# Mixer of an adaLN block: the convolution of the x channels as one projection and three multiply-adds by channel

## The chip, the cores and the metric

The kernel runs on one core of a Trainium2 chip. The metric is the device time of one execution in microseconds (us); a time given for a kernel is the median of several executions. The engines are named as in the profile: PE (TensorE, matmul), DVE (VectorE), ACT (ScalarE), POOL (GpSimd), SP (SyncE, here only DMA issues). The profile is one recorded execution.

## The reference, cut to what matters

Two layers follow each other. Layer 0 is a Mamba-2 mixer and a mixture of experts whose contribution is zero for these inputs' capacity rule; layer 1 is attention and a second mixture of experts. Only the mixer's front is changed. For each of 8 sequences of 512 tokens (`h`, 128 features, after layer norm and modulation):

```
zxbcdt = h @ in_proj_w.T                      # z: 256, xBC: 512, dt: 4 channels
xBC = conv_general_dilated(xBC, conv_w, padding=[(3, 0)], feature_group_count=512)   # 4 taps, by channel
xBC = silu(xBC + conv_b)
xs, B, C = split(xBC, [256, 384])             # x: 256 channels, B: 128, C: 128
h_t = h_{t-1} * exp(dt_t * A) + dt_t * x_t B_t ;  y_t = h_t C_t + D x_t     # the recurrence, then gate, norm, out_proj
```

The convolution is causal and works channel by channel: `out[c, t] = sum over j of conv_w[j, c] * proj[c, t - 3 + j]`.

## The kernel before

The mixer runs over the 8 sequences; each is cut into 4 chunks of 128 tokens. All engines walk through the same list of slots `s`; in a slot `b = s // 4` is the sequence whose recurrence runs, `c = s % 4` the chunk, and `f = b + 1` the sequence whose **front** (projections and convolution) is computed beside it. I call the slots of a sequence slot 0 to slot 3. Each engine has one program in slot order and waits on semaphores; nothing is reordered at run time.

In a slot PE does, in this order: transposes of the x channels and the product of B and C of chunk `s` (L684, L685), the decay exponents (L691), the turning of the gated output of chunk `s - 2` (L699) and of other rows (L701, L705); in slot 2 the transposes that make `h` of the sequence after `f` (L720); in slot 0 half of the z projection (L646 to L648 with `wz`); a part of the front; the outputs of chunk `s - 1` (L740, L745, L748) and its state (L758); the rest of the front; the output projection of chunk `s - 2` (L773) and router logits (L776).

The convolution before is folded into the weights: `wc[j] = conv_w[j] * in_proj_w` for each of 4 taps, so that one block of 128 channels (`conv(f, c)`, one in each slot; 0 and 1 are x, 2 is B, 3 is C) is a sum over 4 taps of projections of shifted `h`. Each product is made of three matmuls of 512 columns (`split3`, lines L646 to L648: high and low parts), so a block has 12 and a sequence 48 of them. ACT evicts each block with Silu and bias (L411) in the slot's second half.

The front's results go through two PSUM banks in turn (`ring`): PE may fill a bank once ACT has evicted what stood in it two places earlier (`f_ev`). In slot 2 ACT also evicts `h` twice (L362, L363). In slot 1 ACT computes dt's softplus and decay (Exp, Ln, Exp: L351, L353, L402), each behind a table load of its own, and the Silu of L411 needs a fourth.

DVE does, in each slot: x times dt (L500, needs L684), a scan of the decays (L506), the carried part of the output (L512, needs L748), the masked product (L515), layer-norm rows (L536), sum, state and gate (L543, L548, L557), then after the output projection the residual (L580), logits (L584) and statistics. In slot 2 it also makes the layer norm statistics of the sequence two ahead (L566, L592, L601) and the low part of `h` (L625); slot 3 begins with L487, which needs POOL's L301. POOL takes small powers (L276, L281, L301) and, one in each of slots 1 to 3, a 128x512 step of the residual (L288, L291, L294). ACT's square sum of a gated chunk (L417) releases POOL's L281.

The first xmm of a sequence, L684 of slot 0, waits for the last eviction of that sequence's front (`wait(pe, "f_ev", ring["conv", b, 3] + 1)`), because it reads all four blocks `xc`.

## Time and profile before

| | us |
|---|---|
| median of 3 runs (641.12 to 645.06) | 642.77 |
| the profiled execution | 641.31 |
| its span, first to last instruction | 639.5 |
| start, until L684 of the first slot of the recurrence | 44.0 |
| one sequence of the mixer in steady state | 33.97 |
| PE busy over the span | 551.4 (86%) |
| DVE busy | 430.2 (67%) |
| ACT busy | 351.0 (55%) |
| POOL busy | 267.8 (42%) |

The mixer with a front beside it runs from 44 to about 276 us (seven sequences); the eighth has no front to feed, and attention and the experts follow. The conv matmuls stand in three groups of the page, L646, L647 and L648 with `wc`, 128 instructions each, one line of each block's split. A matmul's duration in the page overlaps with its neighbours' (busy mean 0.41 us where one starts every 0.23 us), so PE's time is read here from starts, not from busy sums.

### The profile page before, as it was taken

The page shows a single profiled execution, that of the slowest core. Times are in us where ns is not written, and L with a number is a line of the kernel's source. Part 1 is how long each engine was busy: PE and PEld are TensorE (multiplying, and loading weights), DVE is VectorE, ACT ScalarE, POOL GpSimd, SP SyncE. Part 2 cuts the span into 40 slices and gives each one's busy share as a digit, 9 for nine tenths or more (in the row PEclk, how much of TensorE's full clock was granted, in tenths as well). Part 3 has the DMA queues.
Part 4 walks back from the last instruction along what each step waited for, and adds up shares of the span by engine and source line. Part 5 has one row for each costly group of instructions (what it writes and reads, how often), then busy time and mean ns, then how long its engine had stood idle before and what let it go on. Part 6 is the DMA issues. An engine that isn't in the chain of part 4 may idle for free.

```text
span 639.5 us, 13885 instructions
## 1 busy us (share of the span) xinstructions
PE 551.4 (86%) x3521; PEld 458.6 (72%) x3521; DVE 430.2 (67%) x1631; ACT 351.0 (55%) x988; POOL 267.8 (42%) x323
## 2 busy tenths in 40 slices
PE   5779999999898989978689999983499999999593
PEld 3557777778787777767467777773499999999441
DVE  3543858576767757568568999997366666666267
ACT  4557484848485765634445655551266666656224
POOL 2211424041424242322102766667366666677333
PEclk9779999999999999989989999996699999999797
DMA  8399999990000000000054111111222222222383
GB/s 284 122 249 174 174 173 189 173 195 20 1 1 18 2 18 2 17 1 17 17 175 141 43 36 40 41 42 50 58 65 69 71 71 70 70 71 66 111 209 100
DMA packets 76003, 55.05 MB, mean 86 GB/s; under 512 B 10520, under 2 KB 68888, under 8 KB 75664
## 3 DMA queue, kind: packets, MB, share of 16 engines
q1 hardware_dynamic: 70352, 43.39, 34.1%
q0 software_dynamic: 4320, 8.99, 4.2%
q10 hardware_dynamic: 1248, 1.71, 0.7%
q8 instruction: 34, 0.56, 0.4%
q14 instruction: 49, 0.40, 0.2%
HBM read 40.88 MB, written 31.58 MB: 113 GB/s over the span
## 4 chain that ended last, share of the span: by engine, by line
PE 56%; issue 17%; DVE 16%; POOL 4%; DMA 4%; ACT 2%; ACTq 1%; DVEq 0%; SPq 0%; POOLq 0%
PE bank L1799 11%; PE bank L1817 10%; PE bank L646 3%; PE bank L748 3%; PE bank L1669 3%; PE bank L1685 3%; PE bank L648 3%; PE bank L647 3%; PE bank L745 2%; PE bank L1675 2%; POOL queue L1224 1%; DMA arena<-in_conv_w 1%; PE bank L740 1%; PE bank L1790 1%; PE bank L699 1%
## 5 line engine op out<-in xcount | busy, mean ns | idle before, releaser
L281 POOL TENSOR_TENSOR arena<-arena,half_neg 128x1 f32<-128x1 f32 x32 | 17.5, 548 | 195.5 <-ACT arena L417 195.5
L1264 POOL DMA_INDIRECT results<-arena x71 | 76.2, 1073 | 53.8 <-ACT arena L1363 49.4
L1799 PE MATMUL bank<-front,arena 128*128 128x128 f32 x568 | 77.9, 281 | 1.7 <-issue 0.8
L1817 PE MATMUL bank<-h_all,front 128*128 x568 | 75.2, 275 | 0.2 <-issue 0.2
L1224 POOL DMA_INDIRECT queue<-arena,pos x64 | 63.0, 984 | 29.0 <-issue 13.8
L1799 PEld LDWEIGHTS bank<-front,arena 128*128 128x128 f32 x568 | 70.6, 195 | 4.2 <-issue 3.4
L646 PE MATMUL bank<-h_hi,wc_hi 128*128 128x512 f32 x128 | 59.8, 467 | 13.5 <-ACT arena L411 12.2
L1817 PEld LDWEIGHTS bank<-h_all,front 128*128 128x128 f32 x568 | 69.1, 192 | 0.3 <-issue 0.3
L1582 DVE COPY arena<-arena 128x516 f32 x71 | 34.8, 490 | 43.6 <-PE bank L1799 34.8
L647 PE MATMUL bank<-h_hi,wc_lo 128*128 128x512 f32 x128 | 52.8, 412 | 0.0
L648 PE MATMUL bank<-h_lo,wc_hi 128*128 128x512 f32 x128 | 52.7, 412 | 0.0
L411 ACT ACTIVATE arena<-bank,arena 128x512 f32<-128x512 f32 x32 | 22.0, 687 | 55.7 <-PE bank L648 55.6
L1357 ACT ACTIVATE front<-bank 128x128 f32<-128x128 f32 x71 | 19.7, 277 | 54.3 <-PE bank L1790 54.3
L1595 DVE TENSOR_SCALAR front<-bank,arena 128x128 f32<-128x128 f32 x142 | 42.8, 342 | 4.6 <-PE bank L1799 4.5
L1685 PEld LDWEIGHTS bank<-front 128*128 128x128 f32 x256 | 34.1, 195 | 14.4 <-issue 13.9
L1378 ACT ACTIVATE front<-bank,arena 128x128 f32<-128x128 f32 x142 | 43.1, 353 | 1.4 <-PE bank L1799 1.4
L646 PEld LDWEIGHTS bank<-h_hi,wc_hi 128*128 128x128 f32 x128 | 25.6, 200 | 21.4 <-ACT arena L411 13.9
L512 DVE TENSOR_TENSOR arena<-bank,arena 128x256 f32<-128x256 f32 x24 | 10.2, 424 | 42.9 <-PE bank L748 42.9
L506 DVE TENSOR_TENSOR_SCAN arena<-bank,arena 128x512 f32<-128x512 f32 x32 | 38.9, 1214 | 0.2
L1363 ACT ACTIVATE arena<-arena 128x128 f32<-128x128 f32 x71 | 28.5, 402 | 16.1 <-DVE arena L1602 13.3
L1307 ACT ACTIVATE arena<-bank,nmx 128x512 f32<-128x512 f32 x32 | 22.1, 690 | 27.3 <-DVE nmx L1432 26.7
L748 PE MATMUL bank<-arena 128*128 128x64 f32 x256 | 35.6, 262 | 0.0
(265 smaller groups left out, 1457.8 us busy)
## 6 DMA issues: line engine op xcount, KB each, us to landing
queue<-in_pad_rows SPq DMA_DIRECT2D x8, 2178.0 KB, 33.1
arena<-queue SPq DMA_DIRECT2D x71, 66.0 KB, 1.8
rows<-mod_rows SPq DMA_DIRECT2D x8, 384.0 KB, 5.9
x_keep<-x SPq DMA_DIRECT2D x8, 256.0 KB, 2.0
arena<-in_w SPq DMA_DIRECT2D x1, 2048.0 KB, 9.1
h_all<-in_w SPq DMA_DIRECT2D x1, 2048.0 KB, 8.2
h_all<-results SPq DMA_DIRECT2D x8, 256.0 KB, 4.8
arena<-results SPq DMA_DIRECT2D x8, 256.0 KB, 5.2
```

The costliest lines, as they stand in the source:

```text
L506: v.tensor_tensor_scan(lt[:, s % 2, :], bank[3][:], ident4[:], 0.0, ALU.mult, ALU.add).then_inc(S["s_lt"], 1)
L646: t_.matmul(dst, l_hi, r_hi, start=first, stop=False)
L647: t_.matmul(dst, l_lo, r_hi, start=False, stop=False)
L648: return t_.matmul(dst, l_hi, r_lo, start=False, stop=last)
L748: mm = t_.matmul(bank[5][:, h * HD:h * HD + HD], mt[:, t % 2, h * P:h * P + P], xdt[:, t % 2, h * HD:h * HD + HD], start=False, stop=True, ...
L1224: pool.indirect_dma_start(k.queue, bass.IndirectOffsetOnAxis(ap=pos[:, s, i, c0 + j:c0 + j + 1], axis=0), row[:, s * NC + c0 + j, i, :], N ...
L1264: pool.indirect_dma_start(k.results, bass.IndirectOffsetOnAxis(ap=xg[:, c, D:D + 1].bitcast(I32), axis=0), yw[:, c, :], None).then_inc(S[f ...
L1378: ac.activation(ht[:, p, g * P:g * P + P], bank[2 + p][:, g * P:g * P + P], ACT.Relu, bias=wc[:, p, FF + g:FF + g + 1]).then_inc(S["ht_a"], 1)
L1595: v.tensor_scalar(ht[:, p, g * P:g * P + P], bank[6 + p][:, g * P:g * P + P], wc[:, p, FF + g:FF + g + 1], 0.0, ALU.add, ALU.max).then_inc ...
L1685: mm = t_.matmul(bank[6 + n % 2][:, 0:D], pt[:, n % 3, i * P:i * P + P], vv[:, s % 2, i, :], start=(i == 0), stop=(i == NC - 1))
L1799: mm = t_.matmul(bank[(2 if g < NG // 2 else 6) + p][:, g * P:g * P + P], wc[:, p, g * P:g * P + P], xt[:, p, :], start=True, stop=True)
L1817: mm = t_.matmul(bank[4 + p][:, 0:D], ht[:, p, g * P:g * P + P], w2[:, e, g, :], start=(g == 0), stop=(g == NG - 1))
```

## The change

For the two x blocks the taps are no longer in the matmul. PE makes the plain projection (`flat(f, i)`, three matmuls of 512 columns instead of twelve), ACT evicts it twice, once scaled by the last tap into `xc` and once as it is into `raw0` or `raw1` (behind three zero columns), DVE adds the other three taps as multiply-adds over shifted views of raw (`tap`), and ACT applies Silu in place (`silu`). B and C keep the folded form. The taps are brought onto partitions by 8 small matmuls at the start. The work of the front is put into other slots: both flats in slot 0, B in slots 1 and 2, C in slots 2 and 3; the six taps of a sequence stand two each in slots 1, 2 and 3. L684 of slot 0 waits for the Silus of both x blocks too.

```diff
-        wc_hi = sb("wc_hi", [P, NTAP, SEQ], F32R); wc_lo = sb("wc_lo", [P, NTAP, SEQ], F32R)
+        wc_hi = sb("wc_hi", [P, NTAP, DI], F32R); wc_lo = sb("wc_lo", [P, NTAP, DI], F32R); wx_hi = sb("wx_hi", [P, DI], F32R); wx_lo = sb("wx_lo", [P, DI], F32R)
+        flat_sb = sb("flat_sb", [P, 1032]); taps = sb("taps", [P, 2, NTAP])
...
-                for i in range(NC):
-                    ring["z", f, i] = len(ring)
+                for part in (("z", f, 0), ("z", f, 1), ("flat", f, 0), ("z", f, 2), ("z", f, 3), ("flat", f, 1)):
+                    ring[part] = len(ring)
...
-            act.dma_start(cw, a["conv_w"]).then_inc(S["w_in1"], 16)
+            act.dma_start(tap_rows, a["conv_w"][0:1, :, 0:DI]).then_inc(S["w_in1"], 16)
+            act.dma_start(cw, a["conv_w"][:, :, DI:]).then_inc(S["w_in1"], 16)
...
+            def flat_leaves(f, i):
+                n = ring["flat", f, i]
+                wait(act, "f_mm", n + 1)
...
+                ac.activation(xc[:, f % 2, i, :], bank[n % 2][:], ACT.Copy, scale=taps[:, i, NTAP - 1:NTAP])
+                wait(act, "s_tap", (NTAP - 1) * (2 * (f - 1) + i + 1))
+                ac.activation((raw0, raw1)[i][:, 3:3 + SEQ], bank[n % 2][:], ACT.Copy).then_inc(S["f_ev"], 1)
+
+            def silu(f, i):
+                wait(act, "s_tap", (NTAP - 1) * (2 * f + i + 1))
+                ac.activation(xc[:, f % 2, i, :], xc[:, f % 2, i, :], ACT.Silu, bias=conv_b[:, i:i + 1]).then_inc(S["x_tap"], 1)
...
                 if front and c == 1:
+                    flat_leaves(f, 1)
...
                 if front and c == 0:
+                    flat_leaves(f, 0)
                     z_leaves(f, 2)
                     z_leaves(f, 3)
...
-                if front:
+                if front and c == 2:
+                    silu(f, 0)
+                if front and c == 3:
+                    silu(f, 1)
+                if front and c >= 2:
                     n = ring["conv", f, c]
...
+            def tap(f, i, j):
...
+                v.scalar_tensor_tensor(out=xc[:, f % 2, i, :], in0=(raw0, raw1)[i][:, j:j + SEQ], scalar=taps[:, i, j:j + 1], in1=xc[:, f % 2, i, :],
+                                       op0=ALU.mult, op1=ALU.add).then_inc(S["s_tap"], 1)
...
+                if front and c:
+                    tap(f, *{1: (0, 2), 2: (0, 0), 3: (1, 1)}[c])
...
+                if front and c:
+                    tap(f, *{1: (0, 1), 2: (1, 2), 3: (1, 0)}[c])
...
                 if chunk(s):
                     wait(pe, "f_ev", ring["conv", b, 3] + 1)
+                    wait(pe, "x_tap", 2 * (b + 1))
...
-                if front and c:
-                    conv(f, c, (0, 1))
+                if front and c == 2:
+                    conv(f, 2, (3,))
...
+                        flat(f, 0)
                         z(f, 2)
                         z(f, 3)
...
-                if front:
-                    conv(f, c, (2, 3) if c else (0, 1, 2, 3))
+                if front and c == 0:
+                    flat(f, 1)
+                if front and c == 1:
+                    conv(f, 2, (0, 1, 2))
+                if front and c == 2:
+                    conv(f, 3, (0,))
+                if front and c == 3:
+                    conv(f, 3, (1, 2, 3))
```

How the rows of two engines move. First DVE in slot 3 of a sequence (the scan is the SCALAR_TENSOR_TENSOR of 128x512 with a bank; `da`, `da_bd` are the decays of the front; the last row is the residual). Before:

```order
L512 TENSOR_TENSOR arena<-bank,arena 128x256 [waits s_y2,s_ymm]
L515 TENSOR_TENSOR arena<-arena,bank 128x512 [waits s_lt]
L520 CAST da<-bank 48x127 [waits d_bd,o_w]
L523 SCALAR_TENSOR_TENSOR arena<-bank,arena 16x128 [waits o_w]
L525 TENSOR_TENSOR da<-bank,da 16x127 [waits d_hi]
L529 TENSOR_TENSOR da_bd<-da,arena 48x512 [waits set_pick,s_lmm,o_r]
L536 TENSOR_SCALAR arena<-x,arena 128x128 [waits s_amm,l2_rs]
L543 TENSOR_TENSOR arena<-arena,bank 128x256 [waits s_yz,s_y1]
L548 TENSOR_TENSOR arena<-arena,bank 128x256 [waits s_sd,s_smm]
L557 TENSOR_TENSOR arena<-arena 128x256 [waits s_y2,s_ss,s_amm]
L580 SCALAR_TENSOR_TENSOR x<-bank,arena,x 128x128 [waits res_x,s_rr,o_w]
```

and the changed kernel there, from behind the scan (L475 is a tap: the first of the two is tap 1 of block 1, the second tap 0 of block 1):

```order
L475 SCALAR_TENSOR_TENSOR arena<-arena 128x512 [waits s_tap,f_ev]
L556 TENSOR_TENSOR arena<-bank,arena 128x256 [waits s_y2,s_ymm]
L559 TENSOR_TENSOR arena<-arena,bank 128x512 [waits s_lt]
L564 CAST da<-bank 48x127 [waits d_bd,o_w]
L567 SCALAR_TENSOR_TENSOR arena<-bank,arena 16x128 [waits o_w]
L569 TENSOR_TENSOR da<-bank,da 16x127 [waits d_hi]
L573 TENSOR_TENSOR da_bd<-da,arena 48x512 [waits set_pick,s_lmm,o_r]
L580 TENSOR_SCALAR arena<-x,arena 128x128 [waits s_amm,l2_rs]
L587 TENSOR_TENSOR arena<-arena,bank 128x256 [waits s_yz,s_y1]
L592 TENSOR_TENSOR arena<-arena,bank 128x256 [waits s_sd,s_smm]
L601 TENSOR_TENSOR arena<-arena 128x256 [waits s_y2,s_ss,s_amm]
L475 SCALAR_TENSOR_TENSOR arena<-arena 128x512 [waits s_tap,f_ev]
```

The last tap of block 1 stands behind the whole of slot 3's recurrence; the residual (now L626) is the next row behind it. Second, ACT from the decays' exponential in slot 2 to the end of slot 3. Before, L411 is the Silu eviction of a block and L417 the square sum:

```order
L395 ACTIVATE arena<-arena 128x64 x3
L411 ACTIVATE arena<-bank,arena 128x512 [waits s_ymm,f_mm]
L417 ACTIVATE arena<-arena 128x257 [waits s_ss,s_rr,s_yz]
L373 ACTIVATE arena<-bank 128x256 [waits o_w,s_amm]
L383 ACTIVATE h_all<-bank,mod 128x128
L385 ACTIVATE h_next<-bank,mod 128x128
L411 ACTIVATE arena<-bank,arena 128x512 [waits s_ymm,f_mm]
L417 ACTIVATE arena<-arena 128x257 [waits s_ss,s_rr,s_yz]
```

and now (L353 is the Silu in place, L443 the Silu eviction, L449 the square sum, L400 the turned rows):

```order
L423 ACTIVATE arena<-arena 128x64 x3
L353 ACT_TABLE_LOAD
L353 ACTIVATE arena<-arena 128x512 [waits s_tap]
L443 ACTIVATE arena<-bank,arena 128x512 [waits s_ymm,f_mm]
L449 ACTIVATE arena<-arena 128x257 [waits s_ss,s_rr,s_yz]
L400 ACTIVATE arena<-bank 128x256 [waits o_w,s_amm]
L410 ACTIVATE h_all<-bank,mod 128x128
L412 ACTIVATE h_next<-bank,mod 128x128
L353 ACTIVATE arena<-arena 128x512 [waits s_tap]
L443 ACTIVATE arena<-bank,arena 128x512 [waits s_ymm,f_mm]
L449 ACTIVATE arena<-arena 128x257 [waits s_ss,s_rr,s_yz]
```

The Silu's table load moved from the end of slot 1 into slot 2, ahead of the square sum, and in each of slots 2 and 3 a Silu that waits for a tap stands ahead of the eviction.

## Rows read from the trace of the kernel before

**Rows 1.** Busy time by slot 2, 3, 0, 1 and their sum; us, then engines.
```profile
123.61:133.95 10.34, 7.92 (x50) 6.59 (x49) 6.25 (x26) 7.92 (x19) 3.27 (x5) 1.00 1.28 159
133.95:141.36 7.41, 7.33 (x44) 5.99 (x44) 6.84 (x22) 1.77 (x4) 3.90 (x6) 1.00 1.16 223
141.36:150.94 9.58, 9.01 (x59) 7.62 (x58) 6.03 (x20) 6.07 (x23) 2.11 (x3) 1.00 0.17 54
150.94:157.58 6.64, 6.64 (x45) 5.70 (x43) 4.67 (x16) 6.33 (x16) 1.10 (x2) 1.00 0.01 2
sum 33.97, PE 30.90 PEld 25.90 DVE 23.80 ACT 22.09 POOL 10.38; mean PE 7.72 PEld 6.47 DVE 5.95 ACT 5.52 POOL 2.59
```
**Rows 2.** Timeline of PE in slot 2: start us, us, what [idle before <-releaser].
```profile
127.09 0.50 PE L646 MATMUL bank<-h_hi,wc_hi 128*128 128x512 f32 x1 [1.39 <-ACT arena L411]
...
128.61 0.59 PE L740 MATMUL bank<-arena 128*128 128x256 f32 x2
...
133.95 0.29 PE L678 MATMUL bank<-ident,arena 128*48 128x128 f32 x1 [1.03 <-DVE lg L584]
```
**Rows 3.** Timeline of DVE in slots 2 and 3.
```profile
130.52 0.42 DVE L512 TENSOR_TENSOR arena<-bank,arena 128x256 f32<-128x256 f32 x1 [3.90 <-PE bank L748]
...
133.49 0.33 DVE L580 SCALAR_TENSOR_TENSOR x<-bank,arena,x 128x128 f32<-128x128 f32 x1
...
134.28 0.90 DVE L601 TENSOR_SCALAR arena<-arena 128x4 f32<-128x4 f32 x1
...
136.81 0.41 DVE L500 TENSOR_TENSOR arena<-bank,arena 128x256 f32<-128x256 f32 x1
...
138.75 0.42 DVE L512 TENSOR_TENSOR arena<-bank,arena 128x256 f32<-128x256 f32 x1 [0.41 <-PE bank L748]
...
142.28 0.42 DVE L557 TENSOR_TENSOR arena<-arena 128x256 f32<-128x256 f32 x1
```
**Rows 4.** Groups of instructions by line: xcount, then busy us, mean ns of one.
```profile
L515 DVE TENSOR_TENSOR arena<-arena,bank 128x512 f32<-128x512 f32 x32 | 21.8, 680 | 0.3
L411 ACT ACTIVATE arena<-bank,arena 128x512 f32<-128x512 f32 x32 | 22.0, 687 | 55.7 <-PE bank L648 55.6
L1299 ACT ACTIVATE front<-bank 128x512 f32<-128x512 f32 x32 | 19.1, 597 | 4.5 <-PE bank L1675 4.5
```
**Rows 5.** Timeline of ACT from slot 1's end, and in the next slot 1.
```profile
125.06 1.28 ACT L411 ACT_TABLE_LOAD   x1
...
127.34 0.77 ACT L362 ACTIVATE arena<-bank,mod 128x512 f32<-128x512 f32 x1
...
128.66 0.38 ACT L373 ACTIVATE arena<-bank 128x256 f32<-128x256 f32 x1
...
129.76 1.09 ACT L395 ACTIVATE arena<-arena 128x64 f32<-128x64 f32 x4
...
154.84 0.37 ACT L373 ACTIVATE arena<-bank 128x256 f32<-128x256 f32 x1
```
**Rows 6.** Timeline of POOL in slot 2.
```profile
133.55 0.55 POOL L281 TENSOR_TENSOR arena<-arena,half_neg 128x1 f32<-128x1 f32 x1 [3.17 <-ACT arena L417]
134.07 1.09 POOL L291 TENSOR_TENSOR arena<-arena,rows 128x512 f32<-128x512 f32 x1
135.26 1.02 POOL L301 TENSOR_TENSOR arena<-arena,half_neg 128x4 f32<-128x4 f32 x1
```
**Rows 7.** Timeline of DVE in slot 2 with no layer norm ahead (sixth recurrence).
```profile
234.83 0.35 DVE L580 SCALAR_TENSOR_TENSOR x<-bank,arena,x 128x128 f32<-128x128 f32 x1 [0.17 <-PE bank L776]
...
236.60 0.41 DVE L500 TENSOR_TENSOR arena<-bank,arena 128x256 f32<-128x256 f32 x1
```
**Rows 8.** Timeline of PE at the start: the first front.
```profile
34.65 0.80 PE L646 MATMUL bank<-h_hi,wc_hi 128*128 128x512 f32 x1 [4.26 <-ACT arena L411]
...
44.02 0.44 PE L684 MATMUL bank<-ident,arena 128*128 128x128 f32 x2 [0.78 <-ACT arena L411]
```
**Rows 9.** Timeline of PE behind the last front.
```profile
283.23 1.22 PE L773 MATMUL bank<-arena 128*128 128x128 f32 x4 [2.36 <-DVE arena L571]
```

More of the change, by code:

```diff
@@ L324, in z_leaves @@
                     wait(act, "w_mul", NTAP)
+                    wait(act, "w_lo", 2)
                 if f >= 2:
@@ L335, in body @@
                     ac.activation(wz_hi[:], wz[:], ACT.Copy).then_inc(S["w_hi"], 1)
+                    ac.activation(wx_hi[:], wx[:, 0:DI], ACT.Copy).then_inc(S["w_hi"], 1)
                     for j in range(NTAP):
@@ L656, in z, with flat, conv @@
                 split3(bank[n % 2][:, 0:DI + NH], h_hi[:, f % 2, at], h_lo[:, f % 2, at], wz_hi[:], wz_lo[:], True, True).then_inc(S["f_mm"], 1)
[L658 to L659 removed]
+            def flat(f, i):
+                n = ring["flat", f, i]
                 wait(pe, "f_ev", n - 1)
[L661 to L663 removed]
+                wait(pe, "w_lo", 2)
+                at = slice(i * P, i * P + P)
+                split3(bank[n % 2][:], wx_hi[:, at], wx_lo[:, at], h_hi[:, f % 2, 3:3 + SEQ], h_lo[:, f % 2, 3:3 + SEQ], True, True).then_inc(S["f_mm"], 1)
+            def conv(f, i, some):
+                n = ring["conv", f, i]
+                wait(pe, "f_ev", n - 1)
+                wait(pe, "w_lo", NTAP + 2)
+                at = slice((i - 2) * P, (i - 2) * P + P)
+                for j in some:
+                    mm = split3(bank[n % 2][:], wc_hi[:, j, at], wc_lo[:, j, at],
                                 h_hi[:, f % 2, j:j + SEQ], h_lo[:, f % 2, j:j + SEQ], j == 0, j == NTAP - 1)
[L665 removed]
+                if some[-1] == NTAP - 1:
                     mm.then_inc(S["f_mm"], 1)
@@ L711, in body @@
                     t_.matmul(bank[7][:, 400:416], cum_t[:, P - 1:P].broadcast_to([16, P]), ident[0:16, 0:16], start=True, stop=True).then_inc(S["o_w"], 1)
+                if s == -4:
+                    pe.wait_ge(S["w_in1"], 32)
+                    for i in range(2):
+                        for j in range(NTAP):
+                            mm = t_.matmul(bank[3][:, 32 + i * NTAP + j:33 + i * NTAP + j], tap_rows[:, j, i * P:i * P + P], ident[0:1, 0:1], start=True, stop=True)
+                    mm.then_inc(S["c_mm"], 1)
                 if front and c == 0:
```

50 lines of the change are left out of this document (31 added, 19 removed).

## The prediction, as put on record before the run

> **What bounds the kernel now.** I read three views of the profile, in this order: the busy times by stretch, then the timelines of PE, DVE, ACT and POOL over one steady sequence, then the groups of instructions for durations. The stretches are cut at L684, with which PE begins a slot; I call those times P2 (123.61), P3, P0 (141.36), P1 (150.94) and the next P2 (157.58). The reader should see first that a sequence takes 33.97 us with PE busy 30.90 of it, while DVE is busy 23.80 and ACT 22.09 [rows 1]. So PE leads, with three small stalls: 1.39 us in slot 2 on ACT's late L411, 1.03 us between slots 2 and 3 on DVE's L584 [rows 2], 0.40 in slot 0. DVE stands idle for 10.2 us a sequence, 3.9 of them in slot 2 [rows 3].
>
> But the second thing to see is that the engines hand each other one chain. In slot 2 DVE cannot go past L512 before PE's L748; from there it runs without a gap to the end of slot 3 [rows 3]. Before the change nothing at the head of slot 0 waits for that: L684 of slot 0 needs only the front's last eviction.
>
> **Part 1, matmuls removed.** Two blocks go from 12 to 3 matmuls: 18 fewer a sequence. Six of them stand between 127.09 and 128.61, so one costs 0.25 us [rows 2], and 18 cost about 4.4: slot 0 loses 6, slot 1 loses 3, slot 2 loses 6, slot 3 loses 3. If PE's stream were all that counts, a sequence would take 29.5 us.
>
> **Part 2, taps added on DVE.** Six multiply-adds of 128x512 a sequence. The trace has none of this kind; the nearest row is L515, two tensors of 128x512 in 0.68 [rows 4]. Bounds: 0.60 from start to start (the next instruction overlaps the end) and 0.75 with a scalar read by partition. I take 0.65 in a row and 0.74 to the end where somebody waits. That is 3.9 us; DVE's busy time becomes 27.7, still below 29.5.
>
> **Part 3, evictions.** A flat is evicted twice. A plain copy of 128x512 takes 0.597, one with an operand by partition 0.687 [rows 4]; from start to start 0.6. Slot 0 and slot 1 each get 1.2 us of ACT more, and slots 2 and 3 each a Silu of 0.65. The removed evictions (L411 of slots 0 and 1) give back 0.6 each.
>
> **Part 4, the chain that the new waits close.** This decides, so I walk it, with times behind P2.
> L740 starts 5.00 behind P2 [rows 1, 2]. Without the stall of 1.39 and with three matmuls fewer (0.75) it starts at 2.86, and L512 follows 1.91 later, as now [rows 2, 3]: 4.8. The first tap of slot 2 lies in the old 3.9 us wait and costs nothing; without that cover it would cost 0.65. From L512 to L580 takes 2.97 [rows 3], plus a tap: 8.4. From L580 to the next slot's L500 takes 3.32 [rows 3]: 11.7. There is a second way to that point: L487, just ahead of L500, needs POOL's L301, which is behind L281, which is behind ACT's square sum. ACT begins slot 2 when L720 ends, 2.1 behind P2; the `h` evictions take 1.32, the turned rows 1.10, L395 1.09 [rows 5], then the moved table load 1.28 [rows 5], Silu, eviction and square sum 1.75: 8.6. POOL needs 2.73 from L281 to the end of L301 [rows 6] and L487 another 0.5: 11.9, and some 0.3 more because ACT comes late out of slot 1 (below). I take 12.2.
> Slot 3: L500 to L512 takes 1.94, of which 0.41 is a wait that goes away [rows 3], so 1.53; a tap 0.65; L512 to the end of the gate L557 3.87 [rows 3]; the last tap 0.74. That is 19.0. Now ACT has to do the Silu of block 1 (0.65), the eviction of block C behind it in its queue (0.69), and two semaphores (0.1): P0 comes at 20.45, where it now comes at 17.75 [rows 1]. **+2.7 us.**
> Slot 0: six matmuls fewer and no wait for the gate give 9.58 - 1.5 - 0.4 = 7.7. But the third z block reuses the bank of flat 0, whose two evictions start only after it: ACT ends them about 0.95 after PE is ready. 8.6: **-1.0**.
> Slot 1: PE would need 6.64 - 0.7 = 5.9. ACT, however, has flat 1's evictions ahead of the Exp and Ln loads. The turned rows of slot 1 begin now at 154.84, 3.9 behind P1 [rows 1, 5]; 1.2 later they begin at 5.1 and end at 6.3, while PE's L773, which reads them, is ready at 5.3. PE waits 1.0: 6.85, **+0.2**.
> The sum is 20.45 + 8.6 + 6.85 = 35.9, **+1.9 us a sequence**. PE then idles from about 15.3 to 20.45 in each.
>
> **Part 5, the clock.** PE's idle time at P0 becomes 5 us, and between slots 2 and 3 about 2.4. After an idle time of 2.36 the trace has four transposes in 1.22 us, and after 4.26 a 512-column matmul in 0.80 where it takes 0.50 at full clock [rows 9, 8, 2]: the lower of the two levels, 1.2 instead of 2.4 GHz. After the 1.39 and 1.03 of today's steady state the granted clock stays at 1.00 [rows 1]. So slot 0 probably begins at the lower level. About 1.5 us of slot 0's head (L684 to L705) and the z matmuls would double: bounds 0 and 2.4 us, I take 1.3 a sequence.
>
> **Part 6, the other sequences and the start.** Seven sequences have a front beside them. Four are like the one walked: +7.6. The first has a lighter slot 2 (no earlier sequence's rows), I take +2. The last two have no layer norm ahead: L580 to L500 takes 1.77 instead of 3.32 [rows 7] and L487 is gone, so that P0 comes 0.2 later instead of 2.7, and the sequence is 0.6 shorter each: -1.2. At the start PE waits 4.26 for an eviction behind table loads and then issues 24 matmuls until about 43.2, partly at the lower clock [rows 8]. Half of these 24 go (-4.3), the first L684 waits for the last Silu instead (+0.7), and the load of the conv weights is half as large: -4.5, with bounds -2 and -7. The setup of the taps (8 small matmuls, one copy, one more small weight split) hides behind the gates' steps on DVE. Attention and the experts are not touched.
> Sum: 7.6 + 2.0 - 1.2 - 4.5 = +3.9 at full clock, and 7 x 1.3 = 9.1 for the clock: +13. The profiled execution took 641.3, so 654.3; the median of the runs lies 1.5 above it: about 655.
>
> **Two rules weighed.** L601 took 0.90 us, ending with POOL's L291, where an instruction of its size takes under 0.2: DVE was held by POOL [rows 3, 6]. The Trainium skill ("SBUF — State Buffer", section "SBUF: two separate sides") says that a DVE instruction with two SBUF inputs and a GpSimd instruction exclude each other for the whole instruction. Each tap has two SBUF inputs, so this rule speaks against the change; the rows agree with it for L601, and the rival of the held taps below gives its price. The second is the moved table load: the row has 1.28 and the next activation right behind it. The Trainium skill ("ScalarE: Activation LUTs", section "What ACT_TABLE_LOAD costs") counts 2.66 us for a switch, with a drain; by it POOL's way in slot 2 would be 1.4 longer and the sum some 5.5 us larger. No such drain stands in the rows, and I keep 1.28.
>
> **The rivals.**
> *The clock holds.* If the idle time at P0 is shorter than I think, or matmuls keep the clock up, only +3.9 is left: 647. For it: the clock is 1.00 through all of today's stalls. Against: both longer idle times of the trace were followed by the lower level.
> *PE was the bound, and the taps fit into DVE's idle time.* Then a sequence takes between 29.5 (part 1) and the present 34, the start still gives 4.5, and the time is 606 to 637, say 620. For it: DVE idles 10.2 us and the taps need 3.9. The point that decides is P0: this case needs it at 17.7 or earlier behind P2, so 2.7 us must come out of the stretch from L512 of slot 2 to the Silu of block 1, for instance if POOL's step and the held L601 fall away and the last tap waits for nothing. Against: the DVE stretch is gapless already, and two of the taps come on top.
> *The taps are held by POOL.* POOL is busy 10.4 of 34 us [rows 1], with one step of 1.1 to 1.3 in each of slots 1 to 3. If each of the three taps of the chain meets one, 0.5 to 1.1 each, a sequence is 2 to 3 us longer, times five: 665 to 671. Against: by the walk POOL is idle at the taps of slot 3.
>
> **How the numbers follow.** Forecast (chain and lower clock, own range 649 to 664) 0.50; clock holds 0.22; PE the bound 0.18; held taps 0.10. The range 632 to 670 leaves out the greater part of the third case and a little of the last; its low end is the chain one us shorter a sequence at full clock with the start at -7. A difference of 1% is about what a measurement of this kernel can tell from no change: faster by over 1% (below 636.3) 0.18, within 1% 0.24, slower (above 649.2) 0.58.
>
> **What would show it.** In the profile of the changed kernel: L684's successor at the head of slot 0 waits 3 to 5 us for ACT's Silu eviction, and ACT there for the last tap; a sequence of 35 to 37.5 us; granted clock under 1.00 behind that wait; DVE without idle time from slot 2's carried output to the last tap; PE's wait on ACT in slot 2 gone; a turned-rows wait of about 1 us at the end of slot 1; the first L684 at about 39.5. The prediction is wrong if slot 0 begins without waiting for a tap, if the tap takes much more or less than 0.65, or if the sequence is below 34 us.

## The result and the profile after

| | before | after |
|---|---|---|
| median of 10 runs, us | 642.49 (639.84 to 646.11) | 672.05 (660.38 to 678.46) |
| the profiled execution, us | 641.31 | 665.73 |
| its span, us | 639.5 | 663.9 |
| start, until the first slot's first transpose, us | 44.0 | 40.5 |
| one sequence in steady state, us | 33.97 | 37.1 to 39.6 |
| PE, DVE, ACT, POOL busy, us | 551, 430, 351, 268 | 550, 464, 367, 272 |

The changed kernel is slower: ratio 1.0365, 95% interval 1.031 to 1.042. (The ratio leaves out the five of the changed kernel's ten runs that lie over 1.5% above its fastest; the other five, 660.38 to 669.61, have a mean of 665.8 us, and the spread is this kernel's own, as will be seen.) The forecast was 655 us, with 632 to 670 as its range: the mean behind the ratio and the profiled execution lie in it, the median of all ten 2 us above it. The direction and the mechanism came out, and one term, the clock, was more than twice as large as I had put it.

The lines of the changed kernel: L684 became L739 (the head of a slot), L678 became L732, L500 to L542, L512 to L556, L557 to L601, L580 to L626, L487 to L529, L301 to L307; the tap is L475, the Silu in place L353, the Silu eviction L443. In the runs below the numbers move by a few lines more.

First the stretches of one steady sequence of the changed kernel, as [rows 1] had them: slot 2, slot 3, slot 0, slot 1 (start and end; then length, busy time of PE, PEld, DVE, ACT and POOL with the count of instructions, the granted clock, DMA share and GB/s).

```profile
130.04:138.75 8.71, 6.25 (x44) 5.43 (x42) 8.52 (x28) 8.60 (x20) 3.31 (x4) 1.00 1.21 189
138.75:150.44 11.69, 8.39 (x41) 6.59 (x41) 10.55 (x35) 2.44 (x6) 4.71 (x6) 0.80 0.34 85
150.44:162.90 12.46, 11.56 (x51) 9.84 (x51) 3.78 (x8) 6.49 (x24) 2.11 (x3) 0.64 0.00 0
162.90:169.63 6.73, 6.18 (x41) 5.04 (x40) 5.70 (x18) 6.67 (x18) 1.10 (x2) 1.00 0.00 0
```

Slot 2 is 1.6 us shorter than before and slot 3 is 4.3 longer; DVE is busy 19.1 of their 20.4 us. Slot 0 has six matmuls fewer and takes 2.9 us more, at a granted clock of 0.64. Second, who waits. PE's waits over the mixer (us in total, times, the longest):

```profile
PE bank L739 <- ACT arena L443: 23.7, 8, 3.4
PE bank L732 <- DVE lg L630: 13.7, 6, 2.5
PE bank L692 <- ACT arena L349: 6.2, 7, 0.9
```

Third, the chain behind the first of them, in the timelines of DVE, ACT and PE (start, length, what, and the idle time before it with its releaser):

```profile
132.97 1.60 DVE L475 SCALAR_TENSOR_TENSOR arena<-arena 128x512 f32<-128x512 f32 x1
134.57 0.42 DVE L556 TENSOR_TENSOR arena<-bank,arena 128x256 f32<-128x256 f32 x1
...
138.28 0.34 DVE L626 SCALAR_TENSOR_TENSOR x<-bank,arena,x 128x128 f32<-128x128 f32 x1
...
139.50 1.45 DVE L671 TENSOR_TENSOR h_lo<-arena,h_hi 128x512 fp32r<-128x512 f32 x1
...
141.86 0.57 DVE L529 SCALAR_TENSOR_TENSOR arena<-arena 128x4 f32<-128x4 f32 x1 [0.77 <-POOL arena L307]
142.35 0.41 DVE L542 TENSOR_TENSOR arena<-bank,arena 128x256 f32<-128x256 f32 x1
...
147.97 0.42 DVE L601 TENSOR_TENSOR arena<-arena 128x256 f32<-128x256 f32 x1
148.31 0.74 DVE L475 SCALAR_TENSOR_TENSOR arena<-arena 128x512 f32<-128x512 f32 x1
```
```profile
149.09 0.72 ACT L353 ACTIVATE arena<-arena 128x512 f32<-128x512 f32 x1 [6.37 <-DVE arena L475]
149.72 0.67 ACT L443 ACTIVATE arena<-bank,arena 128x512 f32<-128x512 f32 x1
```
```profile
150.44 0.69 PE L739 MATMUL bank<-ident,arena 128*128 128x128 f32 x2 [3.25 <-ACT arena L443]
```

The last tap runs directly behind the gate (L601), the Silu waits 6.37 us for it, the eviction of C goes behind the Silu, and slot 0 begins 20.40 us behind P2. ACT has had nothing to do for those 6 us, and PE nothing for 3.25.

Over the whole span the 24.4 us divide as follows, from the starts of slots: the seven sequences with a front beside them take 262.7 us instead of 232.5 (+30.2), the start is 3.5 shorter, and what lies behind the last of them 2.3 shorter. The last two figures are of one execution each and not clear of chance: the kernel before with one small DVE step moved (nm1 late, the last run below) took 41.3 us for its start instead of 44.0, and what lies behind takes 360 to 369 us in the kept traces, those without filling too.

### The profile page after: what moved, and what is told of

The parts are those of the page before. It is cut to its first block, busy times and chain, and to the rows that moved or that the text cites. A ratio compares the mean times of both kernels' runs of the same rounds, so it can differ in the third digit from the quotient of the medians.

```text
span 663.9 us, 13805 instructions
## 1 busy us (share of the span) xinstructions
PE 550.3 (83%) x3393; PEld 459.1 (69%) x3393; DVE 464.3 (70%) x1681; ACT 367.3 (55%) x1021; POOL 272.3 (41%) x325
## 4 chain that ended last, share of the span: by engine, by line
PE 46%; issue 28%; DVE 10%; POOL 8%; DMA 3%; ACT 3%; ACTq 1%; POOLq 0%; DVEq 0%; SPq 0%
PE bank L1868 10%; PE bank L1886 10%; PE bank L1738 4%; PE bank L1754 4%; PE bank L1744 2%; POOL queue L1293 1%; PE bank L1859 1%; POOL arena L307 1%; POOL arena L282 1%; PE bank L809 1%; DMA arena<-in_conv_w 1%; PE bank L1729 1%; POOL arena L270 1%; POOL arena L294 1%; DVE arena L475 1%
## 5 line engine op out<-in xcount | busy, mean ns | idle before, releaser
L475 DVE SCALAR_TENSOR_TENSOR arena<-arena 128x512 f32<-128x512 f32 x48 | 41.8, 870 | 0.1
L809 PE MATMUL bank<-arena 128*128 128x64 f32 x256 | 41.1, 290 | 0.0
L809 PEld LDWEIGHTS bank<-arena 128*128 128x128 f32 x256 | 40.4, 225 | 0.0
L353 ACT ACTIVATE arena<-arena 128x512 f32<-128x512 f32 x16 | 11.5, 721 | 50.9 <-DVE arena L475 50.8
L739 PE MATMUL bank<-ident,arena 128*128 128x128 f32 x64 | 15.7, 333 | 25.8 <-ACT arena L443 23.7
L556 DVE TENSOR_TENSOR arena<-bank,arena 128x256 f32<-128x256 f32 x24 | 10.1, 420 | 36.6 <-PE bank L809 36.6
L1754 PE MATMUL bank<-front 128*128 128x128 f32 x256 | 34.6, 279 | 0.0
```

The costliest lines, as they stand in the source:

```text
L475: v.scalar_tensor_tensor(out=xc[:, f % 2, i, :], in0=(raw0, raw1)[i][:, j:j + SEQ], scalar=taps[:, i, j:j + 1], in1=xc[:, f % 2, i, :], op ...
L809: mm = t_.matmul(bank[5][:, h * HD:h * HD + HD], mt[:, t % 2, h * P:h * P + P], xdt[:, t % 2, h * HD:h * HD + HD], start=False, stop=True, ...
L1754: mm = t_.matmul(bank[6 + n % 2][:, 0:D], pt[:, n % 3, i * P:i * P + P], vv[:, s % 2, i, :], start=(i == 0), stop=(i == NC - 1))
```

## The experiments

All are edits of the changed kernel, except where said. P2 to P0 and so on are read from the starts of the slots' first transposes in the profiled execution.

| run | median us | ratio to the kernel before | P2 to P0, P0 to P1, P1 to P2 (a steady sequence) |
|---|---|---|---|
| the changed kernel | 672 | 1.037 (1.031 to 1.042) | 20.4 to 20.9, 10.0 to 12.5, 6.7 |
| last tap early | 636 | 0.986 (0.979 to 0.992) | 17.9, 8.9 (two at 11.5 and 12.0), 6.7 |
| taps empty | 657 | 1.023 (1.018 to 1.028) | 18.7, 11.6 to 12.4, 6.7 |
| PE kept busy in both gaps | 646 | 1.007 (1.003 to 1.010) | 20.4, 8.4, 6.7 |
| nm1 late | 663 | 1.034 (1.028 to 1.041) | 19.9 to 21.0, 8.4 to 11.5, 6.7 |
| taps in slots 0 and 1 | 624 | 0.970 (0.966 to 0.975) | 16.4 to 18.0, 8.4 to 12.0, 6.7 |
| the same, and POOL's way out | 616 | 0.962 (0.958 to 0.967) | 14.8 or 16.3, 8.5, 6.7 |
| early tap, one gap filled | 650 | 1.012 (1.008 to 1.015) | 18.5, 12.4, 6.7 |
| early tap, taps empty | 625 | 0.975 (0.972 to 0.977) | 16.4, 8.5 to 12.0, 6.7 |
| early tap, both gaps filled | 636 | 0.990 (0.985 to 0.994) | 17.9, 8.9, 6.7 |
| taps in 0 and 1, gap filled | 610 | 0.950 (0.945 to 0.955) | 14.8, 8.5, 6.7 |
| before, with nm1 late | 643 | 1.002 (0.999 to 1.004) | 17.7 (one at 19.3), 9.6, 6.6 |
| tap moved past POOL's step | 683 | 1.066 (1.060 to 1.071) | 21.5, 10.1 to 12.4, 6.7 |

### Is it the place of the last tap, or the work of six?

The place alone:

```diff
                 if front and c:
                     tap(f, *{1: (0, 2), 2: (0, 0), 3: (1, 1)}[c])
+                if front and c == 3:
+                    tap(f, 1, 0)
...
-                if front and c:
-                    tap(f, *{1: (0, 1), 2: (1, 2), 3: (1, 0)}[c])
+                if front and c in (1, 2):
+                    tap(f, *{1: (0, 1), 2: (1, 2)}[c])
```

> The last tap of block 1 (tap 0, slot 3) is moved from behind the gate to right behind tap 1 of the same block, so that it no longer stands behind slot 3's recurrence; the work is the same. Chain theory (position): Silu of block 1 and the eviction of C are done at about 16 us behind P2, L739 of slot 0 does not wait for them, P2 to P0 falls from 20.4 to about 17.2, PE then waits up to 0.7 us for the gate at L754, P0 to P1 is about 9.1 and a sequence 33 to 34 us instead of 37.6 to 39.7: ratio to the kernel before 0.975 to 1.00, about 630 to 642 us. Rival (the 3.9 us of taps on DVE cost wherever they stand): a sequence stays above 37 us, ratio 1.02 to 1.04. Rival (the clock falls anyway, from the idle 2.5 us between slots 2 and 3): P2 to P0 17.2 but P0 to P1 10 to 12, 645 to 655 us.

Measured: 636 us, and 17.86 + 8.89 + 6.73 = 33.5 us in the good sequences. One instruction of 0.74 us, whose end moves from 19.0 to 15.4 us behind P2, is worth 5% of the kernel (ratio 1.037 to 0.986), and turns a loss into a gain. PE's wait at the head of slot 0 is gone; what holds it now is DVE's `da` (0.78 us, at the end of slot 3) and the gate (0.43). Two of the six sequences still lost their clock, of which more below.

The work alone, with its places kept:

```diff
-                v.scalar_tensor_tensor(out=xc[:, f % 2, i, :], in0=(raw0, raw1)[i][:, j:j + SEQ], scalar=taps[:, i, j:j + 1], in1=xc[:, f % 2, i, :],
-                                       op0=ALU.mult, op1=ALU.add).then_inc(S["s_tap"], 1)
+                dve.nop(nofuse=True).then_inc(S["s_tap"], 1)
```

> The six multiply-adds of a sequence are left out (their places, waits and signals stay as empty instructions; the output lacks three of the four taps of the x channels). Chain theory (position): Silu of block 1 still waits behind the gate, so that P2 to P0 falls only by the two taps of slot 3 and what POOL's way leaves of slot 2's, to 18 to 19.1; PE still waits 1 to 2.5 us at L739 and the clock partly falls; a sequence 34 to 36.5 us, ratio 0.99 to 1.02, 636 to 655 us. Rival (the work on DVE is what costs): PE becomes the bound, a sequence 30 to 31 us, ratio 0.94 to 0.96, 605 to 617 us.

Measured: 657 us, still 2.3% slower than the kernel before, with no tap computed at all. DVE and ACT at the head of slot 3 and at its end:

```profile
135.61 0.57 DVE L528 SCALAR_TENSOR_TENSOR arena<-arena 128x4 f32<-128x4 f32 x1 [2.33 <-POOL arena L307]
136.10 0.41 DVE L541 TENSOR_TENSOR arena<-bank,arena 128x256 f32<-128x256 f32 x1
```
```profile
141.07 0.72 ACT L353 ACTIVATE arena<-arena 128x512 f32<-128x512 f32 x1 [6.51 <-DVEq L475]
```

DVE stands 2.33 us instead of 0.77 before POOL's L307, and L541 starts 12.37 us behind P2 (123.73), where its counterpart in the changed kernel starts 12.31 behind it: the DVE work saved in slot 2 is only waiting time in front of POOL's way. The Silu still waits 6.5 us, now for an empty instruction. P2 to P0 is 18.69, inside the 18 to 19.1 expected of the chain; the sequences (37 to 38 us) were longer than the 34 to 36.5 expected, since slot 0 stayed at half clock.

Both at once price the work where the place is good:

> The kernel with the last tap early, and the six multiply-adds left out (empty instructions in their places; the output lacks three of the four taps of the x channels). This prices the taps' work once the last of them stands well. Chain theory: POOL's way to the head of slot 3 stays, so that P2 to P0 falls from 17.9 to about 16.4 and no further, a sequence about 32 us, 618 to 630 us, i.e. the work is worth 5 to 15 us, less than the place of one tap. Rival (DVE's work is the greater part): a sequence 30 to 31 us, 605 to 615 us.

625 us, P2 to P0 16.4 as expected. So the taps' work costs about 11 us (636 to 625; by the ratios 7) once they stand well, and the place of the last one about 30 (666, which is 1.0365 times 642.5, to 636).

### What the clock costs

PE's idle time filled with transposes that nobody reads:

```diff
+                if chunk(s) and c in (0, 3):
+                    wait(pe, "s_mt", s)
+                    wait(pe, "s_xdt", s)
+                    for _ in range(26 if c == 0 else 18):
+                        t_.transpose(bank[2][:, 0:P], ident[:], ident[:])
```

> PE is given 26 needless transposes (about 2.8 us) ahead of L739's wait in slot 0 and 18 (about 1.9 us) ahead of L732 in slot 3, which fill most of its idle time; nothing else is changed. Clock theory: the granted clock stays at or near 1.00 through slots 3 and 0, P0 to P1 falls from 10.0 to 12.6 to about 8.5, P2 to P0 stays at 20.4, a sequence about 35.6 us, ratio 0.99 to 1.01, 637 to 648 us. Rival (the level falls for another reason than the idle time, or the slow slot 0 has another cause): P0 to P1 stays above 10, ratio 1.02 to 1.04, 655 to 672 us.

The stretches, in the order of those above:

```profile
123.92:132.85 8.93, 8.46 (x64) 7.43 (x62) 8.74 (x31) 8.60 (x20) 3.50 (x5) 1.00 1.28 174
132.85:144.32 11.47, 9.55 (x66) 8.11 (x66) 10.33 (x32) 2.43 (x6) 4.53 (x6) 1.00 1.27 165
144.32:152.76 8.44, 7.53 (x50) 6.47 (x51) 3.78 (x8) 6.42 (x24) 2.11 (x3) 1.00 0.67 154
152.76:159.50 6.74, 6.18 (x42) 5.05 (x40) 5.69 (x18) 6.68 (x18) 1.10 (x2) 1.00 0.01 2
```

The clock is 1.00 from the second sequence on (0.95 in the first), slot 0 takes 8.4 to 8.5 us in each of these, P2 to P0 is unchanged at 20.40, a sequence 35.58: 646 us. This separates the two parts of the loss. At full clock the seven sequences take 240.3 us (40.68 to 280.96), 7.8 more than before; the other 22.4 of the 30.2 are the clock, 3.2 a sequence. It also explains the spread: behind the first sequence slot 0 took 10.0 to 12.6 us in one execution of the changed kernel, while before it took 9.6 each time; and with PE kept busy eight runs lie within 4 us (644 to 648), where ten of the changed kernel lie within 18.

With the last tap early, two sequences had a slow slot 0. Ahead of one PE had waited 2.40 us for `da` at the end of slot 3, ahead of the other 0.84, hardly more than ahead of the fast ones (0.78):

```profile
168.02 0.71 PE L844 MATMUL bank<-arena 128*128 128x128 f32 x4 [2.40 <-DVE da L571]
```

I left that wait out of account, took the idle 2.48 us between slots 2 and 3 for the cause, and filled that alone (18 transposes, c == 3 only):

> The kernel with the last tap early, and 18 needless transposes on PE ahead of slot 3's first transpose, where it idles 2.5 us for DVE. With the last tap early some sequences took 33.5 us and some 36 to 37, the long ones with a slot 0 at half clock. If the idle 2.5 us between slots 2 and 3 is what brings the level down, every sequence takes 33.4 to 33.8 us here and the time is 627 to 633 us, ratio 0.977 to 0.987, with a smaller spread. If not, some slots 0 are still above 10 us and the time stays at 630 to 643.

Wrong, and instructive: 650 us, all four steady sequences at 37.4 to 37.6. The stretches of slots 3 and 0, and PE at the end of slot 3:

```profile
133.13:142.65 9.52, 7.12 (x40) 5.92 (x40) 8.55 (x23) 2.38 (x5) 4.52 (x6) 0.92 0.62 155
142.65:155.02 12.37, 11.47 (x51) 9.74 (x52) 5.48 (x19) 6.66 (x24) 2.11 (x3) 0.65 0.00 1
```
```profile
141.35 1.22 PE L849 MATMUL bank<-arena 128*128 128x128 f32 x4 [2.40 <-DVE da L571]
```

With the gap filled PE went through slot 3 at full clock, was done sooner, and had its idle time (2.40 us, for `da`) at the end of slot 3, just ahead of slot 0. Without the filling the same kernel looks like this, a good sequence and a bad one (slot 3, slot 0):

```profile
126.30:135.23 8.93, 8.15 (x40) 6.83 (x40) 7.99 (x21) 2.49 (x5) 4.54 (x6) 0.81 1.07 167
135.23:144.12 8.89, 7.56 (x54) 6.45 (x52) 6.05 (x20) 6.43 (x24) 2.11 (x3) 1.00 1.25 180
...
195.88:204.78 8.90, 8.06 (x40) 6.43 (x40) 7.96 (x20) 2.50 (x5) 4.50 (x6) 0.81 0.01 2
204.78:216.80 12.02, 10.69 (x53) 9.28 (x52) 6.04 (x20) 6.67 (x24) 2.11 (x3) 0.72 0.00 0
```

In slot 3 of this version the low level costs nothing, since DVE sets its end either way (8.93 and 8.90 at 0.81; 8.92 at 1.00 in the run below), and it takes up the time that PE would otherwise wait. In slot 0 PE's own work is the bound, and there it costs 3 to 4 us. Why the level was back in time in the first pair and not in the second, whose slots 3 read alike, these runs don't settle. If the reading of the filled gap is right, filling the second one too must mend it (18 more transposes ahead of the output projection of slot 3):

> The run with the last tap early and 18 needless transposes ahead of slot 3 was slower (650 us) than the one without them (636): PE then did slot 3's work at full clock, waited 2.4 us at its end (L844's successor, for DVE's da), and every slot 0 ran at half clock (12.4 us instead of 8.4 to 8.9). Here 18 more transposes fill that second gap too. If the place of the idle time is the reason (what counts is whether PE was idle just ahead of slot 0, where its work sets the time), slot 0 takes 8.4 to 8.9 us in every sequence, P2 to P0 stays at 17.9 to 18.5, a sequence is 33.2 to 34 us and the time 625 to 635 us. If needless transposes cost in themselves, it stays at 645 us or more.

```profile
128.60:137.52 8.92, 8.48 (x58) 7.34 (x58) 7.98 (x21) 2.38 (x5) 4.52 (x6) 1.00 1.25 193
137.52:146.40 8.88, 7.55 (x53) 6.44 (x52) 6.05 (x20) 6.42 (x24) 2.11 (x3) 1.00 0.53 126
```

Every slot 0 takes 8.4 to 9.0 us, P2 to P0 17.85, a steady sequence 33.5 to 33.6, as expected: needless transposes cost nothing in these sequences. The total, 636, is 1 us above the expected band and no better than without any filling: the profiled run was 2.9 us ahead at the head of the last sequence (268.02 against 270.90) and gave back most of it behind that.

All versions with the last tap early or the taps moved tell the same. Their seven kept traces have 42 slots 0 with a front beside them and a sequence ahead. Ten of these stand behind 1.70 to 3.00 us of idle time at the end of slot 3, and all ten are slow (11.5 to 12.4 us); 32 stand behind 1.02 us or less, and 31 of them take 8.4 to 9.0 us. The one exception is the second pair above.

### POOL's way and the held taps

The changed kernel's L529 waits 0.77 us for POOL at the head of slot 3. Moved behind `da_bd`:

```diff
-                if gl < NB and c == 3:
-                    wait(dve, "l1_rs", gl + 1)
-                    wait(dve, "l1_xn", gl)
...
                                     head[:].rearrange("p (h o) -> p h o", o=1).broadcast_to([48, NH, P]), ALU.mult).then_inc(S["d_bd"], 1)
+                if gl < NB and c == 3:
+                    wait(dve, "l1_rs", gl + 1)
+                    wait(dve, "l1_xn", gl)
+                    v.scalar_tensor_tensor(out=nm1[:], in0=mv1[:].rearrange("p c t -> p (c t)")[:, 0::2], scalar=-1.0, in1=rs1[:],
+                                           op0=ALU.mult, op1=ALU.mult).then_inc(S["l1_nm"], 1)
```

> L529 (the layer norm's shift, for the sequence three ahead), which stands at the head of slot 3 on DVE and waits 0.77 us for POOL's L307, is moved behind da_bd (L573) of the same slot, where POOL is done. If POOL's way sets the head of slot 3, as forecast, P2 to P0 falls by 0.6 to 0.8 us (to about 19.7) in the five sequences that have a layer norm ahead, and the time by 3 to 6 us, ratio 1.025 to 1.035. If DVE's own stretch sets it alone, P2 to P0 stays at 20.4 and so does the time.

Inconclusive by the time: 663 us, ratio 1.034, within the spread that the clock makes. In the profile P2 to P0 is 19.91 us in one of the four steady sequences, half a microsecond less, and 20.40, 20.98 and 20.99 in the others; the granted clock of slot 3 was 0.85 in the first, and 0.71, 0.74 and 0.58 in these. With POOL's way gone DVE waits for PE instead, whose outputs come late at the lower level: 0.35 us ahead of the carried output (now L551) in the first, 0.82, 1.41 and 1.42 in the others.

```profile
211.91 0.42 DVE L551 TENSOR_TENSOR arena<-bank,arena 128x256 f32<-128x256 f32 x1 [1.41 <-PE bank L809]
```

One tap of each sequence, tap 0 of block 0 in slot 2, took 1.60 us, where most took 0.72 to 0.74 (shortest, median and longest of the 48: 0.720, 0.740, 1.654). POOL beside it:

```profile
132.76 1.26 POOL L294 TENSOR_TENSOR arena<-arena,rows 128x512 f32<-128x512 f32 x1
133.98 1.06 POOL L270 TENSOR_TENSOR arena<-arena 128x256 f32<-128x256 f32 x1
```

The tap starts at 132.97 and ends 0.55 behind L294's end (134.02); L270, which takes 0.61 where it runs alone, takes 1.06. That is how the Trainium skill ("SBUF — State Buffer", section "SBUF: two separate sides") has it, one instruction at a time; the rows agree to within 0.2 us (a free tap would have ended 0.72 to 0.74 behind L294). What it costs is another matter. The tap moved behind the gate of slot 2, away from POOL's step:

```diff
-                    tap(f, *{1: (0, 2), 2: (0, 0), 3: (1, 1)}[c])
+                    tap(f, *{1: (0, 2), 3: (1, 1)}[c])
...
+                if front and c == 2:
+                    tap(f, 0, 0)
```

(The first place is now for slots 1 and 3 alone; the added lines stand ahead of slot 2's other tap.)

> The changed kernel with tap 0 of block 0 moved, in slot 2, from behind the scan, where it took 1.60 us beside POOL's L294 (other taps 0.72), to behind the gate, where POOL is idle. If DVE and POOL hold each other, no tap takes over 0.8 us, P2 to P3 falls by 0.8 to 0.9 (to about 7.8 to 8.1 instead of 8.7 to 8.9) and P2 to P0 by 0.6 to 0.9 to about 19.6, 655 to 664 us. If the long tap was only waiting for something else, or the place behind the gate is as long, nothing changes.

No tap is held any more, as expected, but the time went the other way: P2 to P0 is 21.5, 1.1 us more, and the time 683 us.

```profile
138.36 0.43 DVE L556 TENSOR_TENSOR arena<-bank,arena 128x256 f32<-128x256 f32 x1 [1.52 <-PE bank L811]
...
141.33 1.60 DVE L475 SCALAR_TENSOR_TENSOR arena<-arena 128x512 f32<-128x512 f32 x2
```

The two taps now take 1.60 together, and nothing holds them. But L556 starts 4.53 us behind P2 (133.83) with the tap gone and 4.53 behind it (130.04) with the held tap in front: there DVE waits for PE anyway, 1.52 us, and the held tap just fitted into that wait. Moved, it stood in DVE's gapless stretch and cost its length; and the Silu of block 0, which now waits for it, holds back ACT's square sum and so POOL's way: L542 starts 13.38 us behind P2 (147.21) instead of 12.31. The expectation took the long row for a cost without asking what ends the wait behind it; the prediction had that right, and lets this tap lie in DVE's old wait [rows 3].

### Versions that beat both kernels

By the chain, taps should stand where DVE idles: slots 0 and 1.

```diff
-                if front and c:
-                    tap(f, *{1: (0, 2), 2: (0, 0), 3: (1, 1)}[c])
+                if front and c == 1:
+                    if f == 0:
+                        for j in (2, 1, 0):
+                            tap(f, 0, j)
+                    tap(f, 1, 2)
...
-                if front and c:
-                    tap(f, *{1: (0, 1), 2: (1, 2), 3: (1, 0)}[c])
+                if front and c < 2 and (f or c):
+                    for part in {0: ((0, 2), (0, 1), (0, 0)), 1: ((1, 1), (1, 0))}[c]:
+                        tap(f, *part)
```

> All six taps leave slots 2 and 3: block 0's three stand at the end of slot 0 ahead of the residual (of the first sequence in slot 1), block 1's three in slot 1 (one behind the scan, two behind the gate); nothing else is changed. Chain theory: DVE's stretch from slot 2 to slot 3 is 2.3 us shorter in slot 2 and 1.4 in slot 3, but POOL's way to L529 (about 11.9 us behind P2) stays as it is and now sets the head of slot 3: P2 to P0 about 16.4, P0 to P1 8.5 to 9, a sequence 31.5 to 33 us, 618 to 634 us. Rival (the taps cost on DVE wherever they stand, now as a wait in slots 0 and 1): a sequence 34 to 36 us, 640 to 655 us.

624 us, P2 to P0 16.4 in three of the four steady sequences, both as expected; two of them lost 3 us in slot 0, and the two cases from above show again in one kernel. Slots 3 and 0, a bad pair and a good one:

```profile
123.85:132.07 8.22, 6.50 (x40) 5.30 (x40) 5.82 (x19) 2.87 (x8) 4.78 (x6) 1.00 1.32 173
132.07:143.80 11.73, 10.47 (x54) 8.99 (x52) 7.39 (x22) 6.67 (x24) 2.11 (x3) 0.71 0.65 148
...
158.71:166.97 8.26, 8.11 (x41) 6.89 (x40) 6.15 (x20) 2.88 (x8) 4.50 (x6) 0.79 0.00 1
166.97:175.57 8.60, 7.58 (x50) 6.46 (x51) 7.12 (x21) 6.43 (x24) 2.11 (x3) 1.00 0.01 2
```

Where slot 3 ran at 1.00, PE had 1.72 us of idle time left at its end, for `da`, and slot 0 was slow; where slot 3 ran at 0.79 it had none, and slot 0 was fast.

Next, nm1 behind `da_bd`, as above, and both Silus in slot 3:

> As the run with the taps in slots 0 and 1, and POOL's way is taken out too: the layer norm's shift (nm1) stands behind da_bd in slot 3, and the Silu of block 0 stands in slot 3 ahead of that of block 1. Chain theory: nothing holds slot 3's head but the residual of slot 2, P2 to P0 falls to 13.5 to 14.5, PE is the bound, a sequence is 29 to 30.5 us with the clock at 1.00, 598 to 615 us. Rival (ACT, busy without a gap in slots 1 and 2, is next, or the clock): a sequence 31.5 us or more, no better than the run without these two moves.

616 us (607 to 620), the profiled run 607. P3 to P0 is 6.62 us at full clock and 8.16 where the level had fallen in slot 3's head (two of the four steady sequences), P2 to P0 14.8 or 16.3 and a sequence 29.95 or 31.65; slot 0 is 8.4 to 8.6 always. Here there is no second gap for the idle time to move to, so that filling the 1.72 us ahead of slot 3 (11 transposes) should help, other than with the early tap:

> The kernel with the taps in slots 0 and 1 and without POOL's way, plus 11 needless transposes (1.2 us) in the 1.7 us that PE idles ahead of slot 3. There, slot 3 took 6.62 us at full clock and 8.16 in those sequences where the level had fallen, and there is no second idle time at slot 3's end. So here, unlike in the run with the early tap, filling the gap should help: every P3 to P0 6.6 to 6.7, a sequence 29.9 us, 600 to 607 us, with less spread. Rival (as in that run, the idle time reappears later and slot 0 slows): P0 to P1 above 9, 610 to 625 us.

```profile
110.27:118.51 8.24, 7.77 (x57) 6.67 (x55) 7.15 (x30) 7.88 (x19) 2.97 (x5) 1.00 1.24 169
118.51:125.11 6.60, 6.39 (x41) 5.44 (x40) 6.50 (x19) 2.99 (x6) 4.62 (x6) 1.00 1.02 186
125.11:133.62 8.51, 7.57 (x50) 6.46 (x51) 7.03 (x21) 6.42 (x24) 2.10 (x3) 1.00 1.14 175
133.62:140.36 6.74, 6.18 (x42) 5.05 (x40) 6.50 (x21) 6.68 (x18) 1.10 (x2) 1.00 1.03 202
```

Every steady sequence takes 30.0 to 30.1 us, PE busy 27.9 of it (the needless transposes counted), all at 1.00: 610 us (604 to 613), 5% faster than the kernel before, if a little above the 600 to 607 expected. Over the seven sequences with a front the filling gained 2.1 us (204.7 against 206.8). That the whole kernel gained from it is less sure, for the two ranges of times overlap: in the profiled run the first three slots of the last sequence, which has no front beside it, ran at a granted clock of 0.50 to 0.78 and took 26.4 us, against 20.7, for the most part at 1.00, in the run without filling; why there and not in the other stays open.

Does that gain belong to nm1's move, and would the kernel before have had it?

> The kernel before with one move alone: the layer norm's shift (nm1, L487) behind da_bd in slot 3. This is what of the best version's gain belongs to that move and not to the taps. In the kernel before DVE runs without a gap from slot 2 to the da of slot 3, on which L773 waits, so that its 0.5 us at the head of slot 3 go from five sequences: 0.3 to 0.6 us each, 638 to 641 us, ratio 0.993 to 1.00. Rival (the layer norm's shift held the kernel before as much as the changed one): 1.5 us each or more, below 635 us.

No: ratio 1.002, a little above the 0.993 to 1.00 expected, and P2 to P0 17.7 us as before in three of the four steady sequences. In the fourth it is 19.33, and the row behind PE's usual wait of slot 2 tells why:

```profile
159.59 0.66 PE L646 MATMUL bank<-h_hi,wc_hi 128*128 128x512 f32 x1 [1.39 <-ACT arena L411]
```

Behind the same wait the first 512-column matmul took 0.50 us and the granted clock was 1.00 in [rows 1] and [rows 2]; here the granted clock of the next 3.7 us was 0.54. So the same wait can be followed by either level, and a single execution doesn't show which.

What wins, then, are most likely the matmuls saved, as soon as the taps stand out of the chain's way: 18 of them at 0.23 to 0.25 us are 4.1 to 4.5 us a sequence, and a sequence is 3.9 shorter. No run takes the other moves without the saved matmuls.

## Why the prediction was right, and where not

- **The chain, P2 to P0.** Forecast 20.45, measured 20.40 to 20.9. Its links, in the sequence shown: the carried output L556 4.8 behind P2, measured 4.53; the residual L626 8.4, measured 8.24; L542, by POOL's way, 12.2, measured 12.31; the end of the last tap 19.0, measured 19.01. The empty taps show that POOL's way, not DVE's, sets the head of slot 3; the early tap shows that the last tap sets P0. The two semaphores for which I had put 0.1 took 0.04 and 0.05. One link was right by luck: 0.3 us of POOL's way were meant for a late ACT, but ACT's square sum ended 8.7 behind P2, as its rows alone gave (8.6). The 0.3 came from POOL instead, whose L307 took 1.47 us where L301 took 1.02 [rows 6], beside a step of DVE (L671, the low part of `h`) that took 1.45 instead of 0.69:

```profile
140.35 1.47 POOL L307 TENSOR_TENSOR arena<-arena,half_neg 128x4 f32<-128x4 f32 x1
```

  So POOL and DVE did hold each other on the chain, though not at a tap; with the tap moved past POOL's step L307 takes 1.02 again and DVE's step 0.69. (L601, which I had taken as the row for that, has one SBUF input; L671 and the taps have two.) And one sign was wrong by my own walk: DVE is not without idle time up to the last tap, if POOL's way ends 0.5 behind DVE's (11.7 and 12.2; DVE waits 0.77).
- **The tap's cost.** 0.65 from start to start and 0.74 to its end, as forecast, and the one held by POOL was hidden, with nothing to spare.
- **Slots 0 and 1 at full clock.** 8.6 and 6.85 forecast, 8.44 and 6.73 measured with PE kept busy, with the two waits named (L349's bank 0.9 us, the turned rows 0.5 where I had 1.0; PE's own work in slot 1 is 6.2 and not 5.9, which made up for half of that).
- **The sequences at full clock.** Four walked: +7.6 forecast, +6.5 measured with PE kept busy (142.3 against 135.8 us); the first +2, measured +3.1; the last two -1.2, measured -1.75. Together +8.4 and +7.8. The 0.2 that I had for P0 of the last two doesn't follow from the walk, which gives 18.4 behind P2 (8.4 and 1.77 in place of 12.2), 0.65 later than 17.75; measured were 17.7 and 17.4. The rival "the clock holds", 647 us, is what that run gave: 646.
- **The start.** -4.5 forecast, -3.5 measured, with the chance named above. The step that the setup of the taps hides on DVE was wrong: the first flat's eviction waits for them. What of the missing 1 us is due to that wait, no run shows.

```profile
22.71 0.69 ACT L347 ACTIVATE arena<-bank,arena 128x512 f32<-128x512 f32 x1 [2.37 <-DVE arena L515]
```

- **The clock, the failed step.** Forecast 1.3 us a sequence with bounds 0 and 2.4; measured 3.2 on average and up to 4.2, both above the upper bound. I had doubled only slot 0's head (1.5 us) and the z matmuls. In the profile the low level lasts from the head of slot 0 through the outputs of chunk 3 into the first flat, 8 to 9 of 12.5 us at worst. It lowers slot 3 too (0.72 to 0.85), at next to no cost, since P2 to P0 is 20.4 with PE kept busy and 20.4 in three of the four sequences here (20.9 in the one at 0.72); there it takes up PE's idle time, which is 3.25 us at P0 and not the 5 that I had. The error was that the length of the slow part came from no row, though the kernel before has one: behind the 4.26 us of idle time in [rows 8] the 512-column matmuls start 0.43 us apart until 40.0, that is over 5.4 us, and 0.23 apart from there:

```profile
39.08 0.63 PE L647 MATMUL bank<-h_hi,wc_lo 128*128 128x512 f32 x1
39.51 0.63 PE L648 MATMUL bank<-h_lo,wc_hi 128*128 128x512 f32 x1
...
40.51 0.40 PE L647 MATMUL bank<-h_hi,wc_lo 128*128 128x512 f32 x1
40.74 0.40 PE L648 MATMUL bank<-h_lo,wc_hi 128*128 128x512 f32 x1
```

  Half of those 5.4 us are lost, 2.7 for one wait; that would have been the estimate, from one row and rough (behind the same wait of the kernel before with nm1 late they start 0.43 apart for 3 us only). [Rows 9], the other row that I used, shows the output projection and not transposes; the reading of its clock stands. With the measured 3.2 in place of 1.3 the sum is 641.3 + 3.9 + 22.4 = 667.6, against 665.7 for the profiled execution.
- **The rivals.** "PE was the bound" (620) fails for this placement of the taps, and holds for another: with the last tap early the time is 636, with all taps in DVE's idle slots 610 to 624. The condition that I named for it, P0 at 17.7 behind P2 or earlier, was about the right one: 17.9 gives 33.5 us a sequence, 14.8 gives 30. "The taps are held by POOL" happened to one tap a sequence, and that cost nothing.
